# Sixteen attention units as one pipeline, with the batch element's other work placed between their steps

## The chip, the cores and the metric

One Trainium2 chip, one NeuronCore of it. The metric is the device time of one execution of the whole kernel in microseconds (us), as the median of several runs. A kernel here is written instruction by instruction for five engines: TensorE (PE), VectorE (DVE), ScalarE (ACT), GpSimd (POOL) and SyncE (SP). Each engine works through its own list in order and waits on semaphores that the others raise.

## The reference, cut to what matters

The input x is 8 batch elements x 512 tokens x 256 channels. The kernel computes a mixture-of-experts layer, an attention layer and the same mixture-of-experts layer again, each behind a layer norm, each added to x:

```
x = x + 0.5 * ffn(layernorm(x))            # 8 experts, the best 2 of each token
x = x + attention(layernorm(x))            # 16 heads of 16 channels
x = x + 0.5 * ffn(layernorm(x))

qkv  = x @ W_qkv + b_qkv                   # per head: q, k, v
attn = softmax(q @ k.T / sqrt(16))         # 512 x 512 per head
out  = concat(attn @ v) @ W_out + b_out
```

The change is in the attention layer, with small edits where the second expert layer begins.

## The kernel before, in words

The kernel has three parts in time. The first expert layer writes x1 (x after that layer) to HBM. The attention layer takes the 8 batch elements one after another and also does the routing (norm, gate logits, best two experts, row numbers) for the second expert layer. The second expert layer sorts the rows by expert through HBM and works through 72 tiles of 128 rows. Both expert layers are the same code (`expert_engines`).

A batch element b is cut into two halves of 8 heads, so there are 16 **units** U = 2b + c. A unit has three kinds of work:

- **Maxima** (`pe_max_tile`, L798): 32 products of 128 queries by 512 keys, each into one PSUM bank. DVE reduces two neighbouring banks at once to the row maxima (L959, 1,024 columns in, 2 out), so 16 reductions a unit. PE turns the maxima round (L890), ACT negates them and sends them by two small DMAs (L927, L931) into a spare row of the stacked q, so that the score products come out with the maximum taken off.
- **Scores** (L861): 32 products, keys by queries, in two banks (4 and 5) by turns. ACT takes exp of each (L909), and the product with step s waits for the exp of step s-2.
- **PV** (`pe_pv`, L809): the exps times v, in four pairs a unit, then the copy of the heads' sums (L902), their transposes (`pe_heads`, L817) and the division by the sums (`dve_normalise`, L942 and L945).

The q and k of a unit are stored as **stacks** (`qst`, `kst`): each is split into a high and a low part in `act_prep` and `dve_prep` (L729, L708), the parts go to HBM by `sp_parts` (L770, L772; four stores of 256 KB for each half), and `sp_stack` (L784, L789) loads them back into the rows of the stacks by 14 DMAs. Both are in SP's list. There are three stack buffers, one buffer `part` for the split tiles, which both halves share, and one HBM buffer for each half.

The function `attention` sets the order for all engines. Its `turn` for element b is:

```
unit(before, 1, (b, 0, ubuf(b, 0)), None, after)
if after is not None:
    prep(after, before)
project(before, after)
unit(b, 0, (b, 1, ubuf(b, 1)), before, None)
```

One `unit` call computes the scores of one unit while it computes the maxima of the next, three tiles ahead (`LEAD = 3`). Between the two unit calls stand, by themselves, `prep` of the next element (layer norm transposes L328, products for q and k L749, for v L757) and `project` of the element before (transposes L1005, products L1022, addition to x L1032). The routing of the element before (`pe_norm`, `pe_logits` L354, `pe_ranks`, and on DVE `dve_top2` to `dve_slots`, L380 to L444) is spread over the second unit. Before the first turn stand `prep(0)`, the maxima of unit 0 without scores, and `prep(1)`.

## Time and profile before

| | us |
|---|---|
| median of 3 runs | 1481.51 |
| lowest and highest | 1481.11 and 1484.35 |
| the profiled execution, its own time | 1477.67 |
| its span, first to last instruction | 1475.6 |
| PE busy | 1273.3 (86%) |
| DVE busy | 778.9 (53%) |
| ACT busy | 495.5 (34%) |
| POOL busy | 410.1 (28%) |

The span is the profiled execution's stretch from the first to the last instruction; some 2 us lie around it. The shares are means over three parts that have different limits: the expert layers stand at roughly 110 to 420 us and 1170 to 1475 us, the attention layer between them. A matmul's end in the profile is modelled, so that in a row of matmuls each seems to last until after the next has begun; the distance between two starts says what one costs, and a PE that waits a little between short matmuls still counts as busy.

### The profile page before, as it was taken

The page shows a single profiled execution, that of the slowest core. Times are in us where ns is not written, and L with a number is a line of the kernel's source. Part 1 is how long each engine was busy: PE and PEld are TensorE (multiplying, and loading weights), DVE is VectorE, ACT ScalarE, POOL GpSimd, SP SyncE. Part 2 cuts the span into 40 slices and gives each one's busy share as a digit, 9 for nine tenths or more (in the row PEclk, how much of TensorE's full clock was granted, in tenths as well). Part 3 has the DMA queues.
Part 4 walks back from the last instruction along what each step waited for, and adds up shares of the span by engine and source line. Part 5 has one row for each costly group of instructions (what it writes and reads, how often), then busy time and mean ns, then how long its engine had stood idle before and what let it go on. Part 6 is the DMA issues. An engine that isn't in the chain of part 4 may idle for free.

```text
span 1475.6 us, 22578 instructions
## 1 busy us (share of the span) xinstructions
PE 1273.3 (86%) x5748; PEld 799.7 (54%) x5749; DVE 778.9 (53%) x2038; ACT 495.5 (34%) x931; POOL 410.1 (28%) x328
## 2 busy tenths in 40 slices
PE   4536999999956799898998989898886499999997
PEld 4434666666633445454454545454443266666665
DVE  6672333333324666767677676768652433333333
ACT  3001222222200264545545454546553022222221
POOL 3776333333330000201102021202020333333333
PEclk9999999999976799999999999999999599999999
DMA  9743444443327444323344444333200333444433
GB/s 332 270 130 79 65 65 64 65 64 64 62 36 158 77 82 78 107 68 77 91 87 102 101 102 101 91 81 80 54 30 15 91 62 65 64 65 64 65 64 43
DMA packets 102884, 127.68 MB, mean 87 GB/s; under 512 B 16288, under 2 KB 75680, under 8 KB 102560
## 3 DMA queue, kind: packets, MB, share of 16 engines
q1 hardware_dynamic: 73808, 89.08, 24.5%
q0 software_dynamic: 27456, 36.46, 15.3%
q10 hardware_dynamic: 1552, 1.34, 0.4%
q8 instruction: 30, 0.49, 0.1%
q14 instruction: 38, 0.31, 0.1%
HBM read 64.83 MB, written 63.87 MB: 87 GB/s over the span
## 4 chain that ended last, share of the span: by engine, by line
PE 72%; DVE 10%; POOL 5%; issue 5%; DMA 4%; ACT 2%; SPq 1%; ACTq 0%; DVEq 0%; POOLq 0%
PE ps L584 17%; PE ps L602 17%; PE ps L861 7%; PE ps L798 7%; PE ps L809 5%; PE ps L593 4%; DVE mx L959 4%; POOL xs_lists L454 4%; PE ps L749 4%; PE ps L575 2%; DMA qst<-mT 2%; PE ps L1022 2%; PE ps L757 2%; PE ps L328 2%; DVE parts L312 2%
## 5 line engine op out<-in xcount | busy, mean ns | idle before, releaser
L959 DVE TENSOR_REDUCE mx<-ps 128x2 f32<-128x1024 f32 x256 | 307.6, 1220 | 97.1 <-PE ps L798 96.9
L909 ACT ACTIVATE probs<-ps 128x512 f32<-128x512 f32 x512 | 284.0, 597 | 217.3 <-PE ps L861 208.5
L584 PE MATMUL ps<-w1s,xT 128*128 x576 | 275.0, 600 | 0.4 <-issue 0.3
L798 PE MATMUL ps<-kst,qst 128*128 128x512 f32 x512 | 227.7, 462 | 52.1 <-DVE mx L959 20.1
L602 PE MATMUL ps<-w2s,osb 128*128 x1152 | 272.2, 379 | 0.0
L861 PE MATMUL ps<-qst,kst 128*128 128x512 f32 x512 | 224.3, 443 | 9.2 <-ACT probs L909 7.8
L602 PEld LDWEIGHTS ps<-w2s,osb 128*128 128x128 f32 x1152 | 207.8, 190 | 22.4
L629 DVE COPY osb<-ps 128x512 f32<-128x512 f32 x144 | 99.6, 692 | 211.0 <-PE ps L593 211.0
L798 PEld LDWEIGHTS ps<-kst,qst 128*128 128x128 f32 x512 | 100.8, 202 | 151.2 <-DVE mx L959 82.1
L670 POOL DMA_INDIRECT out<-attn,tidx x72 | 111.9, 1555 | 191.9 <-DMA out<-attn,tidx 174.4
L670 POOL DMA_INDIRECT x_after_ffn<-attn,tidx x72 | 111.5, 1548 | 181.9 <-DMA x_after_ffn<-attn,tidx 170.4
L322 POOL TENSOR_TENSOR rstd<-veps,mhalf 128x4 f32<-128x4 f32 x24 | 24.7, 1031 | 466.8 <-DVE veps L297 466.7
L620 ACT ACTIVATE parts<-ps 128x512 f32<-128x512 f32 x144 | 86.1, 598 | 202.2 <-PE ps L584 202.2
L615 ACT COPY xT<-ps 128x256 f32<-128x256 f32 x144 | 53.6, 373 | 289.9 <-PE ps L575 289.8
L639 DVE TENSOR_SCALAR attn<-ps,wrow 128x256 f32<-128x256 f32 x144 | 69.7, 484 | 153.4 <-PE ps L602 153.4
L861 PEld LDWEIGHTS ps<-qst,kst 128*128 128x128 f32 x512 | 99.6, 195 | 75.4 <-ACT probs L909 59.1
L584 PEld LDWEIGHTS ps<-w1s,xT 128*128 128x128 f32 x576 | 99.7, 193 | 71.6 <-issue 71.5
L809 PE MATMUL ps<-probs,vs 128*17 128x512 f32 x1024 | 123.0, 598 | 0.6
L593 PEld LDWEIGHTS ps<-ident,parts 128*128 128x128 f32 x576 | 72.0, 141 | 75.1 <-issue 74.9
L454 POOL DMA_INDIRECT xs_lists<-parts,slot x64 | 62.9, 982 | 175.4 <-DVE slot L444 137.6
L575 PE MATMUL ps<-ident,parts 128*128 128x128 f32 x288 | 56.4, 278 | 36.9 <-DMA parts<-xs_lists 36.9
L593 PE MATMUL ps<-ident,parts 128*128 128x128 f32 x576 | 86.4, 273 | 0.0
(133 smaller groups left out, 1040.8 us busy)
## 6 DMA issues: line engine op xcount, KB each, us to landing
parts<-xs_lists SPq DMA_DIRECT2D x144, 130.0 KB, 2.1
qk_parts<-parts SPq DMA_DIRECT2D x64, 256.0 KB, 4.3
qst<-qk_parts SPq DMA_DIRECT2D x96, 128.0 KB, 4.1
kst<-qk_parts SPq DMA_DIRECT2D x96, 128.0 KB, 6.5
x<-in_L_attn_X SPq DMA_DIRECT2D x8, 512.0 KB, 5.2
w1s<-in_L_ffn_W SPq DMA_DIRECT2D x8, 512.0 KB, 7.5
w2s<-in_L_ffn_W SPq DMA_DIRECT2D x8, 512.0 KB, 8.5
x_after_ffn<-x SPq DMA_DIRECT2D x8, 512.0 KB, 6.7
```

Of the source, the lines that this page charges most:

```text
L454: nc.gpsimd.indirect_dma_start(out=xs_dram[:, :], out_offset=bass.IndirectOffsetOnAxis(ap=slots_of(r, b)[:, i, k:k + 1], axis=0), in_=xn[: ...
L584: mm = nc.tensor.matmul(ps[:, 2 + w, :], xsT[:, w, c * P:(c + 1) * P], w1s[:, ds(e, 1), c:c + 1, :].rearrange("p a b f -> p (a b f)"), sta ...
L593: mm = nc.tensor.transpose(ps[:, 4 + w, c * P:(c + 1) * P], hid[:, w, c * P:(c + 1) * P], ident[:])
L602: mm = nc.tensor.matmul(ps[:, 6 + w, 0:D], hidT[:, w, c * P:(c + 1) * P], w2s[:, ds(e, 1), c:c + 1, :].rearrange("p a b f -> p (a b f)"), ...
L620: nc.scalar.activation(hid[:, w, :], ps[:, 2 + w, :], ACT.Relu).then_inc(q.relu, 1)
L629: nc.vector.tensor_copy(hidT[:, w, :], ps[:, 4 + w, :]).then_inc(q.hT, 1)
L670: nc.gpsimd.indirect_dma_start(out=total[:, :], out_offset=bass.IndirectOffsetOnAxis(ap=tidx[:, j:j + 1], axis=0), in_=ysb[:, j % 4, :], i ...
L798: return nc.tensor.matmul(ps[:, s % 4, :], qst[:, u3, pair, qt * P:(qt + 1) * P], kst[:, u3, 2 * pair + par, :], start=True, stop=True)
L809: mm = nc.tensor.matmul(ps[32 * hh:32 * hh + VW, O_BANK, :], vs[:, vbuf(b), kt, h, :], probs[:, (32 * ubuf(b, c) + 4 * m + hh) % PSLOTS, : ...
L861: nc.tensor.matmul(ps[:, 4 + s % 2, :], kst[:, ubuf(b, c), 2 * pair + par, kt * P:(kt + 1) * P], qst[:, ubuf(b, c), pair, :], start=True, ...
L909: nc.scalar.activation(probs[:, (32 * ubuf(b, c) + s) % PSLOTS, :], ps[:, 4 + s % 2, :], ACT.Exp, scale=LOGIT_SCALE).then_inc(s_exp, 1)
L959: nc.vector.tensor_reduce(dst, ps[:, bk:bk + 2, :].unsqueeze(2), AXX, ALU.max).then_inc(s_red, 1)
```

## The change

The function `attention` and its `prep`, `unit` and `project` are replaced by one loop over U = -1 to 15 with 32 steps s in each pass, the same loop on every engine. In step s of pass U, PE computes the maxima tile s + 8 of unit U + 1 (which from s = 24 on is tile s - 24 of unit U + 2) and the score tile s of unit U. Everything else is a small piece (a lump) behind a numbered step:

```diff
+        def pe_unit(eng, U):
+            pr, vv, pj, rt = prepared(U), valued(U), projected(U), routed(U)
+            for s in range(32):
+                V, t = divmod(32 * (U + 1) + s + LEAD, 32)
+                if V < NU:
+                    pe_max(eng, V, t)
+                if s == 25 and U + 1 < NU:
+                    pe_max_row(eng, U + 1)
+                if scored:
+                    pe_score(eng, U, s)
+                    if s in (10, 18, 26):
+                        for m in (0, 1):
+                            pe_pv(eng, U, (s - 10) // 4 + m)
...
+                if pj is not None:
+                    if s == 10:
...
+                        pe_attnT(eng, pj, 0, T_BANK)
+                    if s == 11:
+                        pe_attnT(eng, pj, 1, A_BANK)
+                    if s in (13, 14):
+                        pe_project(eng, pj, s - 13, T_BANK)
+                    if s in (16, 17):
+                        pe_project(eng, pj, s - 14, A_BANK)
...
+                    if s in (15, 16):
+                        eng.wait_ge(npr.ev0, pr + 1)
+                        eng.wait_ge(npr.ev1, pr + 1)
+                        pe_qk(eng, 0, 0, s - 15, A_BANK)
```

An odd pass prepares an element (`pr`: norm, q and k) and routes one (`rt`); an even pass makes the v products (`vv`), projects the element before (`pj`) and begins its routing up to the gate logits. The rest of the change:

- **Maxima one bank at a time.** Three banks (0, 1, 2) are a ring for the maxima tiles; DVE reduces each tile by itself, 128x512 to 128x1, so 32 reductions a unit. The scores keep banks 4 and 5, PV keeps bank 6, and all lumps share banks 3 (`A_BANK`) and 7 (`T_BANK`).

```diff
+            nc.vector.tensor_reduce(mx[:, U % 2, col:col + 1], ps[:, max_bank(U, s), :], AXX, ALU.max
+                                    ).then_inc(s_red, 1)
```

- **Work moved from DVE to ACT** inside the loop: the rows of both layer norms (`act_rows`), the second chunk of their transposes (`act_norm_chunk`) and the second copy of the transposed heads (`act_attnT`).
- **Buffers.** The split tiles of the two halves have a buffer each (`part`, `part2`), the first two elements have others in `probs`, HBM has a buffer for each half of even and odd elements, the norm rows have their own places (`xn_n`, `xn_r`). Part of them lies in the `w2s` weights of the last five experts, which SP loads again (5 x 512 KB) near the end of the attention layer:

```diff
+            all_sent(eng, r1, B - 2)
+            for e in range(E - KEPT_OUT, E):
+                eng.dma_start(w2s[:, e:e + 1], w2_rows[:, e:e + 1]).then_inc(s_w, 16)
+            sp_result(eng, B - 1)
```

- **SP's list.** `sp_stack` for unit U + 2 is issued at the start of pass U, behind the last score of unit U - 1; x1 of the element after next is loaded in the even pass, behind the result's store and ACT's norm rows.
- **Beginning.** x1 of elements 0 and 1 is loaded at once and both are prepared (`pe_first` and its like) before the first maxima; the k rows of the first stack are issued from ACT:

```diff
+                if b == 0:
+                    eng.wait_ge(s_part, STORES)
+                    stack_k(eng, 0, 0)
```

What this does to the order is seen best at three places. The first is PE between the scores of an element's second unit and of the next element's first one, before the change (L890 the maxima's turn, L809 PV, L328 norm transposes, L817 and L1005 transposes of the heads, L749 q and k, L757 v, L1022 the projection, L798 maxima, L861 scores):

```order
L890 MATMUL ps<-ident,mx 32x128
L809 MATMUL ps<-probs,vs 17x512 x8
L328 MATMUL ps<-ident,parts 128x128 x8
L817 MATMUL ps<-ident,osb 128x128 x4
L749 MATMUL ps<-xT,wqkv 128x512 x4
L757 MATMUL ps<-wqkv,xT 128x256 x4
L1005 MATMUL ps<-ident,attn 128x128 x8
L749 MATMUL ps<-xT,wqkv 128x512 x4
L757 MATMUL ps<-wqkv,xT 128x256 x4
L1022 MATMUL ps<-wout,osb 128x256 x8
L798 MATMUL ps<-kst,qst 128x512 x4
L861 MATMUL ps<-qst,kst 128x512
```

and the same engine in the middle of an even pass of the changed kernel (L837 maxima, L873 scores, L893 PV, L927 transposes of the heads, L939 the projection), steps 10 to 14:

```order
L893 MATMUL ps<-probs,vs 17x512 x8
L927 MATMUL ps<-ident,attn 128x128 x4
L837 MATMUL ps<-kst,qst 128x512
L873 MATMUL ps<-qst,kst 128x512
L927 MATMUL ps<-ident,attn 128x128 x4
L837 MATMUL ps<-kst,qst 128x512
L873 MATMUL ps<-qst,kst 128x512
L837 MATMUL ps<-kst,qst 128x512
L873 MATMUL ps<-qst,kst 128x512
L939 MATMUL ps<-wout,osb 128x256 x2
L837 MATMUL ps<-kst,qst 128x512
L873 MATMUL ps<-qst,kst 128x512
```

The transposes and the projection stood in a block with no score product between them; now one or two score steps stand between any two of their pieces, and ACT has exps to do in between.

The second place is DVE in the routing of an element, before the change (L380 to L389 the best two experts, L394 to L400 the one-hot rows, L407 the counts, L959 the reductions of the maxima):

```order
L380 COPY lg<-ps 128x32
L384 MAX m<-lg 128x8 x4
L388 MAX_INDEX i<-m,lg 128x8 x4
L389 TENSOR_TENSOR gap<-m 128x4
L959 TENSOR_REDUCE mx<-ps 128x2
L394 CAST i8f<-i 128x8
L396 TENSOR_TENSOR oh<-i8f,e_f 128x64
L400 TENSOR_TENSOR both<-oh 128x32
L959 TENSOR_REDUCE mx<-ps 128x2
L407 TENSOR_TENSOR cum<-cum,both 128x8 x4
```

and in the first steps of an odd pass after it (the same work in L386 to L406, L862 the reductions, L294 the statistics of the next element's norm):

```order
L294 BN_STATS stats<-x 128x6 x2
L862 TENSOR_REDUCE mx<-ps 128x1
L386 COPY lg<-ps 128x32
L390 MAX m<-lg 128x8 x4
L394 MAX_INDEX i<-m,lg 128x8 x4
L395 TENSOR_TENSOR gap<-m 128x4
L862 TENSOR_REDUCE mx<-ps 128x1
L294 BN_STATS stats<-x 128x6
L862 TENSOR_REDUCE mx<-ps 128x1
L400 CAST i8f<-i 128x8
L402 TENSOR_TENSOR oh<-i8f,e_f 128x64
L406 TENSOR_TENSOR both<-oh 128x32
```

A reduction of 128x1 now stands behind each step in place of one of 128x2 behind every second, and the statistics of the next element and the routing of an earlier one have come into the same steps.

The third place is the beginning of the attention layer. SP's list before:

```order
L1177 DMA x<-x_after_ffn 128x4x256
L770 DMA qk_parts<-parts 128x512
L772 DMA qk_parts<-parts 128x512
L770 DMA qk_parts<-parts 128x512
L772 DMA qk_parts<-parts 128x512
L784 DMA qst<-qk_parts 16x4x512 x6
L784 DMA kst<-qk_parts 16x4x512 x6
L789 DMA qst<-xs_lists 1x16x128 x2
```

and ACT's list after (L729 copies of the norm's transposes, L754 the high parts of q and k, L802 the k rows of the first stack, L850 and L854 the first maxima's row):

```order
L729 COPY xT<-ps 128x512 x2
L754 ACTIVATE parts<-ps,bcol 128x512 x2
L754 ACTIVATE w2s<-ps,bcol 128x512 x2
L802 DMA kst<-qk_parts 16x4x512 x6
L729 COPY xT<-ps 128x512 x2
L754 ACTIVATE probs<-ps,bcol 128x512 x4
L850 ACTIVATE mT<-ps 32x128
L854 DMA qst<-mT 1x16x128 x2
```

The six k loads of the first stack have left SP's list for ACT's, where they stand ahead of the copies of element 1's norm, and both elements are prepared before ACT's first maxima row.

## Rows read from the trace of the kernel before

**Rows 1.** Busy time by stretch: stretch and its length, each engine's busy time, clock, DMA.

```profile
508.42:580.93 72.51, 67.61 (x320) 34.80 (x319) 48.91 (x61) 41.55 (x76) 3.38 (x2) 0.98 0.41 77
826.00:907.92 81.92, 74.68 (x368) 41.58 (x367) 57.94 (x110) 42.31 (x78) 12.18 (x11) 0.98 0.42 92
989.83:1059.78 69.95, 62.35 (x327) 33.22 (x326) 50.35 (x90) 38.95 (x73) 8.75 (x9) 1.00 0.35 76
1059.78:1129.13 69.35, 59.40 (x293) 29.04 (x294) 30.78 (x73) 38.49 (x72) 8.79 (x9) 0.95 0.07 24
```

**Rows 2.** Timeline of PE, one turn: start, duration, instruction, [idle before, releaser].

```profile
865.90 0.50 PE L798 MATMUL ps<-kst,qst 128*128 128x512 f32 x1 [3.07 <-DMA qst<-mT]
...
873.56 1.91 PE L809 MATMUL ps<-probs,vs 128*17 128x512 f32 x16
875.40 0.50 PE L798 MATMUL ps<-kst,qst 128*128 128x512 f32 x1
...
878.54 0.40 PE L798 MATMUL ps<-kst,qst 128*128 128x512 f32 x1
...
879.01 0.40 PE L798 MATMUL ps<-kst,qst 128*128 128x512 f32 x1
...
896.48 3.67 PE L749 MATMUL ps<-xT,wqkv 128*128 128x512 f32 x8 [0.44 <-DVE xT L338]
899.99 1.89 PE L757 MATMUL ps<-wqkv,xT 128*128 128x256 f32 x8
901.72 1.04 PE L1005 MATMUL ps<-ident,attn 128*128 128x128 f32 x8
...
907.75 3.62 PE L1022 MATMUL ps<-wout,osb 128*128 128x256 f32 x16
...
930.84 1.85 PE L354 MATMUL ps<-wg,xT 128*128 128x8 f32 x16
```

**Rows 3.** Timeline of ACT in the same turn.

```profile
860.53 0.25 ACT L927 ACTIVATE mT<-ps 32x128 fp32r<-32x128 f32 x1
...
882.92 3.46 ACT L909 ACTIVATE probs<-ps 128x512 f32<-128x512 f32 x6 [1.90 <-PE ps L861]
...
902.35 0.59 ACT L1010 COPY osb<-ps 128x512 f32<-128x512 f32 x1 [1.47 <-PE ps L1005]
```

**Rows 4.** Timeline of DVE in the same turn.

```profile
850.85 0.19 DVE L380 COPY lg<-ps 128x32 f32<-128x32 f32 x1 [0.69 <-PE ps L354]
...
852.25 1.22 DVE L959 TENSOR_REDUCE mx<-ps 128x2 f32<-128x1024 f32 x1
853.38 0.16 DVE L394 CAST i8f<-i 128x8 f32<-128x8 uint32 x1
...
855.88 0.17 DVE L414 TENSOR_SCALAR gden<-gexp 128x4 f32<-128x4 f32 x1
...
880.48 0.42 DVE L288 BATCH_NORM_STATS2 stats<-x 128x6 f32<-128x256 f32 x1
...
893.02 1.38 DVE L312 TENSOR_SCALAR parts<-x,rstd,nmr 128x256 f32<-128x256 f32 x4
```

**Rows 5.** Chain that ended last, in order of time: start, length, what.

```profile
472.15 6.17 DMA x<-x_after_ffn
...
1095.37 1.97 DMA qst<-mT
```

**Rows 6.** Costliest groups of the page: a copy of 256 columns on ACT.

```profile
L615 ACT COPY xT<-ps 128x256 f32<-128x256 f32 x144 | 53.6, 373 | 289.9 <-PE ps L575 289.8
```

**Rows 7.** Timeline of PE before the first scores.

```profile
439.73 5.87 PE L749 MATMUL ps<-xT,wqkv 128*128 128x512 f32 x8 [0.88 <-DVE xT L338]
...
462.01 2.04 PE L798 MATMUL ps<-kst,qst 128*128 128x512 f32 x4 [9.53 <-DMA qst<-xs_lists]
...
486.93 0.40 PE L890 MATMUL ps<-ident,mx 128*32 128x128 f32 x1 [1.69 <-DVE mx L959]
...
508.42 0.40 PE L861 MATMUL ps<-qst,kst 128*128 128x512 f32 x1
```

More of the change, by code:

```diff
@@ L245, in macaron_kernel @@
         s_spare = sem("spare_tile_written")
-        s_x1 = sem("x1_loaded")
+        s_x1 = [sem(f"x1_loaded{n}") for n in range(3)]
         s_res = sem("residual_placed")
@@ L761, in macaron_kernel, with pe_qk, pe_v @@
-        LOADS = 16 * 14
+        def pe_qk(eng, c, n, k, bank):
+            mm = nc.tensor.matmul(ps[:, bank, :], wqkv[:, k, n, P * c:P * c + P], xT[:, k, :],
+                                  start=(k == 0), stop=(k == DC - 1))
+            if k == DC - 1:
+                mm.then_inc(s_qk, 1)
+        def pe_v(eng, i, bank):
+            for k in range(DC):
+                mm = nc.tensor.matmul(ps[:, bank, (i % 2) * D:(i % 2) * D + D], xT[:, k, i * P:(i + 1) * P],
+                                      wqkv[:, k, 2, :], start=(k == 0), stop=(k == DC - 1))
+            if i % 2:
+                mm.then_inc(s_v, 1)
@@ new lines, in act_attnT, with pe_project @@
+        def act_attnT(eng, b, c, bank):
+            eng.wait_ge(s_ptr, 2 * b + c + 1)
+            nc.scalar.copy(osb[:, c, :], ps[:, bank, :]).then_inc((s_pev0, s_pev1)[c], 1)
+        def pe_project(eng, b, i, bank):
+            if i == 0:
+                eng.wait_ge(s_pev0, b + 1)
+                eng.wait_ge(s_pev1, b + 1)
+            for k in range(DC):
+                mm = nc.tensor.matmul(ps[:, bank, (i % 2) * D:(i % 2) * D + D], osb[:, k, i * P:(i + 1) * P],
+                                      wout[:, k, :], start=(k == 0), stop=(k == DC - 1))
+            if i % 2:
+                mm.then_inc(s_prj, 1)
@@ new lines, in sp_result, with sp_unit @@
+        def sp_result(eng, b):
+            eng.wait_ge(s_x2, 2 * b + 2)
+            eng.dma_start(out_tok[:, b * TPB:b * TPB + TPB, :],
+                          x[:, xbuf(b) * TPB:xbuf(b) * TPB + TPB, :]).then_inc(s_res, 16)
+        def sp_unit(eng, U):
+            pr, pj = prepared(U), projected(U)
+            if 1 <= U and U + 2 < NU:
+                sp_stack(eng, (U + 2) // 2, U % 2)
+            if pr is not None:
+                for c in range(2):
+                    sp_parts(eng, pr, c)
+            if pj is not None:
+                sp_result(eng, pj)
+            if U % 2 == 0 and (U + 4) // 2 < B:
+                sp_load(eng, (U + 4) // 2)
@@ L1197, in _ @@
             apart(eng)
-            load(0)
+            for b in range(2):
+                sp_load(eng, b)
             eng.wait_ge(s_qzero, 1)
             eng.wait_ge(s_kones, 2)
-            attention(eng, prep, unit, project)
+            sp_first(eng)
+            for U in UNITS:
+                sp_unit(eng, U)
+            all_sent(eng, r1, B - 2)
+            for e in range(E - KEPT_OUT, E):
+                eng.dma_start(w2s[:, e:e + 1], w2_rows[:, e:e + 1]).then_inc(s_w, 16)
+            sp_result(eng, B - 1)
             e1[0](eng)
@@ L1241, in _ @@
             e0[4](eng, x1_dram)
[L1243 to L1251 removed]
+            pool_first(eng)
+            for U in UNITS:
+                pool_unit(eng, U)
+            pool_norm(eng, r1.norm, B - 1)
+            pool_send(eng, r1, B - 1, xn_p)
             eng.wait_ge(s_res, 16 * B)
```

872 lines of the change are left out of this document (484 added, 388 removed).

## The prediction, made before the changed kernel was run

> **What bounds the kernel now.** I read the page's slices first: PE is full in both expert layers and is not in the attention part between them, which is what the change can reach. Then I cut that part at the projections, which the trace shows eight times, and read busy time by stretch [rows 1]. From the first score at 508.42 the stretches are 72.5 us (units 0 and 1), five equal turns of (989.83 - 580.93) / 5 = 81.8 us with two units each, 70.0 us (no preparation left) and 69.35 us. In a turn PE counts as busy for 74.7 of 81.9 us, DVE for 57.9, ACT for 42.3. So PE is nearest to the bound, but its busy time is inflated, since a matmul's modelled end lies beyond the next start.
>
> What PE must do in a turn comes from distances between starts [rows 2]. A maximum and a score together cost 879.01 - 878.54 = 0.47 us, and a turn has 64: 30.1. A pair of PV pieces costs 875.40 - 873.56 = 1.84, eight of them 14.7. Half of q and k costs 899.99 - 896.48 = 3.5, both 7.0; half of v 901.72 - 899.99 = 1.73, both 3.5. By duration, at most: heads' transposes 1.04, projection 3.6, logits 1.85, eight transposes for each of two norms 2.1, four heads' turns of four transposes 2.1. The sum is 66 us (ranks and the maxima's turn, a few tenths, lie inside the rounding of the durations). A turn thus loses 16 us to waits. One kind is in the row of 3.07 us idle, PE waiting for the maxima's small DMA [rows 2]; others stand around preparation and projection, where each PE step waits for ACT's and DVE's copy of the one before; and in score stretches ACT's exps set the pace, six in 3.46, so (3.46 - 0.60) / 5 = 0.57 us a step [rows 3] against PE's 0.47.
>
> **The change part by part.** All against the profiled execution's own 1477.7 us.
>
> *Steady pairs.* PE's 66 us stay. What goes are the waits in the block, since score steps now stand between its pieces. What I expect to remain or to come, per pair of passes:
>
> 1. The maxima's row. From the end of ACT's negation at 860.78 to PE's start at 865.90 it took 5.1 us [rows 2, 3]; where the queues were quiet the DMA's own piece is 1.97 [rows 5], so with the first issue some 2.5. In an odd pass PE has from step 25 to the next step 0 seven steps (3.3), a PV pair (1.84) and a heads' turn (0.5), 5.6 us; ACT is through two exps, a copy and the negation after 2.4, so 7.5 us against 5.6. The stores of the new q and k run just then, so I take the slow value: 1.9 us. An even pass has a norm and the logits as well, and I take 0.4. Bounds 0 and 2.3, taken 2.3.
> 2. DVE in steps 0 to 7 of an odd pass. A reduction now has 512 columns. 1,024 cost 853.38 - 852.25 = 1.13 us from start to start [rows 4], so one costs between half of it, 0.57, and all of it, 1.13; as the cost of DVE's other work follows its columns (four rows of 256 in 1.38, 0.35 each [rows 4]) I take 0.60. Eight are 4.8. To them come best-two 852.25 - 850.85 = 1.40, one-hot rows and counts 855.88 - 853.38 - 1.13 = 1.37, four statistics at 0.34 to 0.42 (1.5), an aggregate at about one statistic (0.5), together 9.6 us. PE reaches step 10 after ten steps (4.7), a PV pair, a heads' turn and the ranks, 7.4 us, and needs the reduction of step 7 there, which ends some 0.4 behind its own tile. It loses 2.6.
> 3. x1 of the next element is loaded only after ACT's norm rows of step 25 and needs 6.17 us [rows 5], which is about PE's way to the next step 0. DVE's statistics wait there with all reductions behind them: 0.5, between 0 and 2.
> 4. The projection at step 13 waits for two copies of 0.59 [rows 3] that stand between exps: 1.0.
> 5. Steps without a lump run at ACT's 0.57 after the first two: about 24 of 64, 0.1 each, 2.4.
> 6. The q and k products wait for the norm's copies: 0.5.
>
> Together 9.3, so a pair takes **75.3 us** for 81.8, and five of them save **32.5**. Without the sixth and half of the first, second and fifth a pair takes 69; if the waits only change places it stays at 82.
>
> DVE's whole work does not bind: 57.9 in a turn, plus 64 x 0.60 - 32 x 1.13 = 2.2, less two sets of norm rows (2 x 1.38) and three copies of about 0.7 that go to ACT, makes some 55. ACT's 42.3 grow by those copies and by eight rows at 0.37 (a copy of 256 columns [rows 6]) to about 47. Both are under 75.
>
> *Beginning.* Before, the first maxima start at 462.01, end at 486.93 (the turned row), and scores start at 508.42, after the preparation of element 1 [rows 7]. Now both preparations come first. PE's first product at 439.73 is not earlier; eight products there take 5.87 where a warm PE needs 3.5 [rows 2, 7], so the first element's products end near 439.73 + 7.0 + 2.4 + 3.5 = 452.6, the second's, after transposes and copies (2.2), near 465.3, with DVE's last v at 466. Thirty-two reductions at 0.60 take 19.2, the row with its DMA 5 to 6: scores from **491** for 508.4, **17.4** saved. The k loads on ACT bring nothing to this sum, since the first stack lands ahead of 466 in either case; their issue on ACT (six at about 0.5) is hidden behind the products of v.
>
> *Units 0 and 1.* Unit 0 has no lumps but PV, so DVE's 0.60 sets ten steps and ACT and DVE most others, 24.5 us, and PE enters it after 25 us at low load; after the idle stretch before 439.73 eight products took 5.87 for 3.5 [rows 2, 7], and I add 2.5 for the same here. Unit 1 with a preparation but no routing takes PE 31.5 and 4.5 of waits. Together 63 for 72.5 [rows 1], **9.5** saved.
>
> *Last units.* Units 12 and 13: 37.2 and, without preparation, 26.3, so 63.5 for 70.0, **6.5** saved. Units 14 and 15 to the last projection: 31, then 24.5 with ACT's exps in the lead, then 6 as before, 61.5 for 69.35, **7.9** saved.
>
> *The rest.* Behind the last projection the same chain stands; its cost does not change. The five weight blocks (2.6 MB) are issued during unit 15 and have over 50 us until they are read. SP's stores and loads move less than the queues carried before: the stacks for unit U + 2 are issued by about step 5 and needed at step 24. I cost both at nothing; without that cover a late stack would stop PE at step 24.
>
> Sum: 32.5 + 17.4 + 9.5 + 6.5 + 7.9 = 73.8, so 1477.7 - 73.8 = 1403.9 on the profiled execution's own time. The median of the runs, 1481.51, stands 3.8 above it; from the median the forecast is **1407.7**.
>
> **Rivals.**
>
> - *The lumps hide all but a few waits* (pair 69). For it: PE would have 66 us of work in 69, and the reductions have three banks in place of two. Against it: ACT's two score banks still tie each score to the exp two steps earlier [rows 3]. Five pairs and the odd and even passes beside them (about six pairs in all) gain 6 x 6.3 more: 1370.
> - *The waits change places* (pair 82). Every lump goes through two banks, 3 and 7, and through ACT and DVE in order; a copy that stands behind an exp, a late x1 and the maxima's row may cost in 64 steps what the block cost in one place. Beginning and last units still gain about 35 in all: 1446.
> - *The reductions do not shrink with their columns.* If a reduction of 512 costs what one of 1,024 did, 1.13, DVE needs 64 x 1.13 + 17 = 89 us a pair and binds: 14 more on each of five pairs, 17 on the first maxima, 30 on units 0, 1 and 12 to 14, so about 1407 + 117 = 1524, slower. It decides from about 1.0 us a reduction on. Against it speaks the 0.35 for rows of 256 columns [rows 4]. The Trainium skill, VectorE: DVE Perf Modes, section on the TRN2 errata, says that a fixed latency is paid by each instruction, so that one large tile pays it once and many small ones each time; its table gives 120 cycles plus the columns at 0.96 GHz from PSUM, an estimate of 0.66 us for 512 columns. By that value the sum would be about 3 us worse, 1411, and this rival falls; the row's 1.22 us for 1,024 agrees with its 1.19.
>
> **How the numbers follow.** The forecast, pair between 72 and 79, has 0.68; full hiding 0.12; waits that change places 0.14; reductions that do not shrink 0.03; no change in practice 0.01; other losses 0.02. The predicted time is that of the first. The range reaches from the full hiding, 1370, to the waits that change places, 1446, which takes in the bounds of the maxima's row and of x1. A measurement of this kernel can tell 0.2% (3 us) from no change. Faster 0.95, same 0.015, slower 0.035.
>
> **What would show it.** Right: first score near 491; distance of the projections near 75 us; PE waits of 1 to 3 us at step 0 of the passes for the maxima's row and near the start of odd passes for DVE; a reduction of 128x512 starting 0.60 after the one before. Wrong: reductions above 0.9 us; projections 80 us apart with PE waiting in most steps; a wait for a stack at step 24; the clock of the attention stretches below the 0.98 of [rows 1].

## The result, and the profile after

The changed kernel takes 1417.3 us (median of 4 runs, 1415.72 to 1418.47) against 1481.97 us of the kernel before, measured beside it (1481.11 to 1484.35): ratio 0.956, 95% interval 0.9544 to 0.9577. The forecast was 1407.7, range 1370 to 1446. The profiled execution has a span of 1414.7 us and an own time of 1416.5; the sum of the prediction for such an execution was 1403.9, so 12.6 us are to be explained.

First the page: share by engine, and the costliest groups of the attention part.

```profile
PE 1259.7 (89%) x5748; PEld 795.2 (56%) x5749; DVE 763.6 (54%) x2220; ACT 525.1 (37%) x1005; POOL 410.1 (29%) x328
...
L862 DVE TENSOR_REDUCE mx<-ps 128x1 f32<-128x512 f32 x512 | 333.0, 683 | 130.1 <-PE ps L837 128.5
...
L837 PE MATMUL ps<-kst,qst 128*128 128x512 f32 x512 | 255.3, 509 | 9.0 <-DVE mx L862 5.7
L873 PE MATMUL ps<-qst,kst 128*128 128x512 f32 x512 | 217.3, 427 | 7.1 <-ACT probs L880 6.4
```

PE is busy for 13.6 us less than before although its products are the same, and the share is up by 3 points. (A PE that waits a little between short matmuls counts as busy, and the mean granted clock of the profiled execution is 0.966 for 0.956 before; how much of the 13.6 each of them makes is not shown.) Second the waits of PE (what waited, for whom, us in total, times, longest), before from 480 to 1140 us:

```profile
PE ps L798 <- DMA qst<-mT: 19.5, 7, 3.1
PE ps L798 <- DVE mx L959: 18.9, 53, 3.0
PE ps L328 <- DVE parts L312: 12.6, 8, 5.8
PE ps L861 <- ACT probs L909: 7.8, 26, 0.5
```

and after from 480 to 1110 us, without the lines of the second expert layer and of the routing just ahead of it:

```profile
...
PE ps L873 <- ACT probs L880: 6.4, 18, 1.1
PE ps L939 <- ACT osb L932: 6.1, 7, 0.9
...
PE ps L837 <- DVE mx L862: 5.1, 12, 0.9
...
PE ps L843 <- DVE mx L862: 2.2, 7, 1.1
```

The wait for the maxima's DMA [rows 2] is gone from the list, that for the reductions has fallen from 20.6 (18.9, and 1.7 for the first unit's turned row [rows 7]) to 7.3, and a wait of the projection for ACT's copies has come. Third the busy time by stretch (columns as in [rows 1]); a stretch here runs from the first score of a pass to that of the next, the first two being the maxima before the scores and pass 0:

```profile
466.00:490.63 24.63, 22.76 (x42) 9.98 (x43) 23.95 (x40) 0.27 (x1) 1.85 (x1) 0.67 0.80 171
490.63:517.07 26.44, 26.44 (x118) 13.47 (x118) 20.35 (x35) 18.02 (x34) 0.00 (x0) 0.92 0.37 64
517.07:551.53 34.46, 34.33 (x162) 17.16 (x162) 25.79 (x50) 24.15 (x46) 3.40 (x2) 1.00 0.48 108
854.20:892.72 38.52, 36.67 (x203) 22.91 (x202) 26.70 (x52) 22.85 (x44) 1.04 (x1) 1.00 0.42 77
892.72:929.49 36.77, 35.24 (x167) 17.60 (x165) 28.88 (x80) 23.63 (x46) 11.16 (x10) 1.00 0.54 123
967.97:996.53 28.56, 28.07 (x142) 13.54 (x141) 23.68 (x66) 18.73 (x36) 7.76 (x8) 1.00 0.43 86
996.53:1033.18 36.65, 32.91 (x178) 19.18 (x176) 20.16 (x42) 22.61 (x44) 1.04 (x1) 0.97 0.05 15
1033.18:1062.00 28.82, 25.45 (x109) 8.95 (x109) 5.30 (x35) 17.69 (x34) 7.75 (x8) 0.86 0.30 97
```

The first score stands at 490.63. Passes 10 and 11 are a pair: 38.52 + 36.77 = 75.29 us for 81.8 before; the mean of the five pairs is 75.6. The last two passes are not where the forecast had them. By the prediction's own parts:

| stretch | forecast | after |
|---|---|---|
| first score at | 491 | 490.63 |
| passes 0 and 1 | 63 | 60.9 |
| passes 2 to 11, five pairs (551.53 to 929.49) | 376.5 | 377.96 |
| passes 12 and 13 (929.49 to 996.53) | 63.5 | 67.04 |
| pass 14 to the last projection at 1068.48 | 61.5 | 71.95 |
| last projection to the end | 346.5 | 346.2 |

The differences are -0.4, -2.1, +1.5, +3.5, +10.5 and -0.3, together 12.7. So the steady part and the beginning came as forecast, and the miss lies in the last four passes.

Timeline of PE in passes 10 and 11 (start, us, instruction, idle before and releaser): the two places where a steady pair still waits longest, and the turn from one pass to the next.

```profile
870.61 1.10 PE L939 MATMUL ps<-wout,osb 128*128 128x256 f32 x4 [0.87 <-ACT osb L932]
...
883.37 0.27 PE L843 MATMUL ps<-ident,mx 128*32 128x128 f32 x1 [0.19 <-DVE mx L862]
...
890.62 1.92 PE L360 MATMUL ps<-wg,xT 128*128 128x8 f32 x16
892.40 0.48 PE L837 MATMUL ps<-kst,qst 128*128 128x512 f32 x1
892.72 0.40 PE L873 MATMUL ps<-qst,kst 128*128 128x512 f32 x1
...
900.62 0.50 PE L837 MATMUL ps<-kst,qst 128*128 128x512 f32 x1 [0.89 <-DVE mx L862]
```

and of ACT and DVE around the maxima's row:

```profile
883.45 1.09 ACT L724 ACTIVATE w2s<-x,nmr,rstd 128x256 f32<-128x256 f32 x2 [0.35 <-DVE nmr L718]
...
886.38 0.25 ACT L850 ACTIVATE mT<-ps 32x128 fp32r<-32x128 f32 x1
886.66 1.17 ACTq L854 DMA_DIRECT2D qst<-mT  x2
```

```profile
881.94 1.28 DVE L862 TENSOR_REDUCE mx<-ps 128x1 f32<-128x512 f32 x2
```

ACT issues the row's DMAs from 886.66, and the score that needs them starts at 892.72 with no wait. Two reductions of 512 columns take 1.28 us, one lasts 683 ns, so the second starts 0.60 behind the first.

### The profile page after: what moved, and what is told of

It is laid out like the page before. It is cut to its first block, busy times and chain, and to the rows that moved or that the text cites. A ratio compares the mean times of both kernels' runs of the same rounds, so it can differ in the third digit from the quotient of the medians.

```text
span 1414.7 us, 22863 instructions
## 1 busy us (share of the span) xinstructions
PE 1259.7 (89%) x5748; PEld 795.2 (56%) x5749; DVE 763.6 (54%) x2220; ACT 525.1 (37%) x1005; POOL 410.1 (29%) x328
## 4 chain that ended last, share of the span: by engine, by line
PE 74%; DVE 8%; ACT 5%; issue 5%; POOL 5%; DMA 1%; ACTq 1%; SPq 0%; DVEq 0%; POOLq 0%
PE ps L587 18%; PE ps L605 17%; PE ps L873 7%; PE ps L837 7%; PE ps L893 6%; PE ps L596 4%; POOL xs_lists L457 4%; PE ps L738 4%; DVE mx L862 4%; PE ps L578 2%; ACT probs L880 2%; PE ps L939 2%; PE ps L745 2%; PE ps L360 2%; ACT w2s L724 1%
## 5 line engine op out<-in xcount | busy, mean ns | idle before, releaser
L862 DVE TENSOR_REDUCE mx<-ps 128x1 f32<-128x512 f32 x512 | 333.0, 683 | 130.1 <-PE ps L837 128.5
L880 ACT ACTIVATE probs<-ps 128x512 f32<-128x512 f32 x512 | 293.6, 602 | 209.0 <-PE ps L873 202.3
L837 PE MATMUL ps<-kst,qst 128*128 128x512 f32 x512 | 255.3, 509 | 9.0 <-DVE mx L862 5.7
L873 PE MATMUL ps<-qst,kst 128*128 128x512 f32 x512 | 217.3, 427 | 7.1 <-ACT probs L880 6.4
L328 POOL TENSOR_TENSOR rstd<-veps,mhalf 128x4 f32<-128x4 f32 x24 | 24.7, 1028 | 464.5 <-DVE veps L303 464.3
L837 PEld LDWEIGHTS ps<-kst,qst 128*128 128x128 f32 x512 | 100.0, 196 | 89.4 <-DVE mx L862 48.1
L873 PEld LDWEIGHTS ps<-qst,kst 128*128 128x128 f32 x512 | 97.7, 192 | 72.1 <-ACT probs L880 55.1
L893 PE MATMUL ps<-probs,vs 128*17 128x512 f32 x1024 | 125.3, 608 | 0.0
L596 PEld LDWEIGHTS ps<-ident,parts 128*128 128x128 f32 x576 | 72.0, 141 | 75.1 <-issue 74.9
L578 PE MATMUL ps<-ident,parts 128*128 128x128 f32 x288 | 56.6, 279 | 37.8 <-DMA parts<-xs_lists 37.8
L457 POOL DMA_INDIRECT xs_lists<-w2s,slot x56 | 54.4, 971 | 87.0 <-DVE slot L447 60.2
```

Source lines behind the costliest of these rows:

```text
L457: nc.gpsimd.indirect_dma_start(out=xs_dram[:, :], out_offset=bass.IndirectOffsetOnAxis(ap=slots_of(r, b)[:, i, k:k + 1], axis=0), in_=xn[: ...
L596: mm = nc.tensor.transpose(ps[:, 4 + w, c * P:(c + 1) * P], hid[:, w, c * P:(c + 1) * P], ident[:])
L837: nc.tensor.matmul(ps[:, max_bank(U, s), :], qst[:, ubuf(U), pair, qt * P:(qt + 1) * P], kst[:, ubuf(U), 2 * pair + par, :], start=True, s ...
L862: nc.vector.tensor_reduce(mx[:, U % 2, col:col + 1], ps[:, max_bank(U, s), :], AXX, ALU.max).then_inc(s_red, 1)
L873: nc.tensor.matmul(ps[:, 4 + s % 2, :], kst[:, ubuf(U), 2 * pair + par, kt * P:(kt + 1) * P], qst[:, ubuf(U), pair, :], start=True, stop=T ...
L880: nc.scalar.activation(probs[:, (32 * U + s) % PSLOTS, :], ps[:, 4 + s % 2, :], ACT.Exp, scale=LOGIT_SCALE).then_inc(s_exp, 1)
```

## The experiments

Every kernel below starts from the changed one. "After" is the changed kernel's 1417.3.

**The lead of the maxima.** The maxima stand three tiles ahead of the scores, as before the change, and the maxima's row goes to steps 30 and 31.

```diff
-        LEAD = 8
+        LEAD = 3
...
-                if s == 25 and U + 1 < NU:
+                if s == 33 - LEAD and U + 1 < NU:
```

> The changed kernel with the maxima only 3 tiles ahead of the scores instead of 8, so that the maxima's row is turned at step 30 (ACT: 31) instead of 25 (26); all else as it is. Theory A (what the steady passes gained is the small DMA of the maxima's row, which now lies under six steps): the DMA needs some 2.5 to 5 us behind ACT's negation and PE has 1.4 us of work left in an odd pass and 3.2 in an even one, so 4 to 8 us a pair of passes come back, with a slow clock behind the longer waits: 1447 to 1480 us. Rival B (the gain is that score steps stand between the pieces of preparation and projection): the row matters little, under 1426 us.

Measured: 1509.89 us, ratio to before 1.0193 (1.0168 to 1.0217), so slower than the kernel before. Rival B (under 1426) is out; theory A has the kind right but its price too low, since its range ends at 1480. In the list of PE's waits this line leads:

```profile
PE ps L873 <- DMA qst<-mT: 68.1, 15, 6.1
```

The timeline of PE at the turn from pass 10 to 11:

```profile
959.35 1.92 PE L360 MATMUL ps<-wg,xT 128*128 128x8 f32 x16
961.12 0.48 PE L837 MATMUL ps<-kst,qst 128*128 128x512 f32 x1
965.50 0.79 PE L873 MATMUL ps<-qst,kst 128*128 128x512 f32 x1 [3.89 <-DMA qst<-mT]
```

The busy time by stretch, first 6 us of pass 11 and then the rest of it:

```profile
965.50:971.50 6.00, 6.00 (x22) 2.21 (x23) 2.81 (x17) 1.79 (x3) 0.00 (x0) 0.55 1.02 135
971.50:1003.00 31.50, 30.45 (x141) 15.59 (x140) 23.85 (x59) 20.86 (x40) 11.18 (x10) 1.00 0.28 102
```

The wait comes back at every pass, some 4.5 us each, and behind it the granted clock is near its lower level for 6 us: the first three steps, to 971.6, take 6.1 us where pass 11 of the changed kernel needs 3.7. Both together are about the 14 us by which a pair is longer (44.25 + 45.25 = 89.5). The lead is worth 93 us here, more than the whole change: the new order without it is worse than the old one. In the old turn the block of preparation and projection stood behind one of the two rows and hid it, and only the other made PE wait, 3.07 us [rows 2]; here both do. The row also takes longer at this place: where the 14 loads of a stack are issued at the turn (the rows of units 1 to 13) its two DMAs land 3.5 to 5.1 us after their issue; for units 14 and 15, behind which no stack is loaded, 1.8 to 1.9. So the 93 us are the price of the short lead together with what it collides with.

**The lumps put together.** The lead stays; v, the projection, the norm's transposes and the q and k products stand in one place each.

```diff
-                    if s in (13, 14):
-                        pe_project(eng, pj, s - 13, T_BANK)
-                    if s in (16, 17):
-                        pe_project(eng, pj, s - 14, A_BANK)
+                    if s == 13:
+                        for i in range(TPB):
+                            pe_project(eng, pj, i, (T_BANK, A_BANK)[i // 2])
```

> The changed kernel with PE's lumps put together again: v at step 0, both transposes at step 10, the whole projection at step 13, both norm transposes at step 12, all q and k products at step 20 (ACT's and DVE's splits at step 20 as well). The maxima stay 8 tiles ahead. Rival B (spreading the lumps is what pays): most of the 6.5 us that a pair gained comes back, 1445 to 1460 us. Theory A: in the kernel before the block itself lost only some 2 us a pair, so 1417 to 1431 us.

Measured: 1447.37 us, ratio 0.9786 (0.9752 to 0.982), 30 us above after and in rival B's range; theory A's, 1417 to 1431, is missed. The edit also puts ACT's and DVE's splits of q and k into one step. PE's waits:

```profile
PE ps L873 <- ACT probs L880: 11.3, 31, 1.1
```

The timeline of PE at step 13 of pass 10, the whole projection in one place:

```profile
893.67 3.69 PE L939 MATMUL ps<-wout,osb 128*128 128x256 f32 x16 [1.05 <-ACT osb L932]
```

and of DVE there:

```profile
897.62 0.69 DVE L862 TENSOR_REDUCE mx<-ps 128x1 f32<-128x512 f32 x1 [4.50 <-PE ps L837]
```

Step 13 takes 5.3 us (and step 20 of an odd pass, with all of q and k, 7.45), and DVE stands idle for 4.5 us around the first; the steps between blocks then run at ACT's 0.57 to 0.62, while in the changed kernel a lump of 0.85 behind a score lets ACT and DVE catch up. Pairs take 79.8 to 81.9 us for 75.6. So both halves of the change count, lead and spreading, and their prices don't add: 93 and 30 us are each the loss when the other stays, for a gain of 65.

**The k loads of the first stack, back on SP.**

```diff
             stack_q(eng, 0, 0)
+            stack_k(eng, 0, 0)
...
-                if b == 0:
-                    eng.wait_ge(s_part, STORES)
-                    stack_k(eng, 0, 0)
```

> The changed kernel with the k loads of the first stack issued by SP behind the q loads, not by ACT. The prediction costed them at nothing, since the first maxima wait for the second element's v: 1415 to 1419 us. Rival (the loads on ACT bring the first stack forward, and the stores behind them on SP): 3 to 6 us slower.

Measured: 1418.64 us (0.9578, 0.9556 to 0.9601), the first score at 492.67 instead of 490.63. The prediction's nothing stands: at most 2 us, which the runs can't tell from none (in the other kernels here, alike up to this place, the first score stands between 490.6 and 492.4).

**The norm rows, back on DVE**, first those of the routing in even passes,

```diff
-                        act_rows(eng, r1.norm, pj, xn_r, (2 * (s - 24), 2 * (s - 24) + 1))
+                        dve_norm_rows(eng, r1.norm, pj, xn_r, (2 * (s - 24), 2 * (s - 24) + 1))
```

> The changed kernel with the norm rows of the routing (steps 24 and 25 of the even passes) made by DVE again, as before the change, not by ACT. Theory C (in steps 24 to 31 of an even pass ACT sets the pace: the four rows cost it 0.59 each, not the 0.37 of the prediction, beside eight exps, two copies and the row's DMA issue, while DVE has time): 1.5 to 2.5 us a pair less and as much in pass 14, 1398 to 1408 us. Rival D (DVE is what binds in the passes, and work moved off it is a gain): slower, 1420 us or more.

then also those of the preparation in odd passes (the same edit at steps 8 and 9):

> As the run with the routing's norm rows on DVE, and the rows of the prepared element (steps 8 and 9 of the odd passes) on DVE too. Theory D' (in steps 0 to 11 of an odd pass DVE is what PE waits for, so 1.4 us more work there is paid in full): about 1 us for each of six odd passes, 1419 to 1424 us. Rival C (ACT's dear rows are what holds PE there): not slower than the 1414.8 us of that run.

Measured: 1414.78 us (0.9548, 0.9525 to 0.9571) and 1421.28 us (0.9597, 0.9576 to 0.9618). An even pass falls from 38.5 only to 38.3, and its steps 24 and 25 stay at 1.36 and 0.96 us: there PE waits for the reductions, as in the changed kernel, not for ACT. Theory C's range, 1398 to 1408, and rival D's, from 1420, are both missed, and by the runs alone the 2.5 us are not clear of noise. In the profile the gain stands in pass 14, where 36.65 us at a clock of 0.97 become 34.20 at 1.00:

```profile
995.59:1029.79 34.20, 31.53 (x177) 18.01 (x176) 21.47 (x46) 20.76 (x40) 1.04 (x1) 1.00 0.05 17
```

With the other rows on DVE too, theory D' holds and rival C is out: odd passes rise from 36.8 to between 37.9 and 38.8 (37.9 to 38.0 where the clock is 1.00), since step 11 takes 2.59 instead of 1.44 us. So moving the rows to ACT pays in odd passes, where DVE has preparation and routing at once, costs 0.2 us in an even one and more in pass 14.

**The copies of the heads a step earlier.** Both transposes stand at step 10, ACT's copies at 10 and 11 instead of 11 and 12, so that the projection at step 13 finds them done.

```diff
                         pe_attnT(eng, pj, 0, T_BANK)
-                    if s == 11:
                         pe_attnT(eng, pj, 1, A_BANK)
...
-                    if s == 11:
+                    if s == 10:
                         act_attnT(eng, pj, 0, T_BANK)
-                    if s == 12:
+                    if s == 11:
                         act_attnT(eng, pj, 1, A_BANK)
```

> The changed kernel with the second transpose of the heads at step 10, behind the first, and ACT's two copies one step earlier (10 and 11). The term of the prediction says that the projection at step 13 waits 1.0 us for the second copy, which stands behind two exps; the trace shows 0.9 idle there in each of seven passes. If that wait is real it goes: 5 to 7 us less, 1410 to 1413 us. Rival (ACT is behind anyway and the wait turns up at the next exp): no change, 1416 to 1419 us.

Measured: 1417.98 us (1413.68 to 1420.87; 0.9563, 0.9537 to 0.9589): no gain, which is the rival's number. But its reason does not hold: the projection's wait for `osb` is gone from PE's list and an even pass takes 37.98 for 38.52. What ate it in the profiled execution (1420.87, the slowest of the four) stands at the beginning of the odd passes. The timeline of PE around the start of pass 9, with the logits (L360) ahead of it:

```profile
815.51 2.29 PE L360 MATMUL ps<-wg,xT 128*128 128x8 f32 x16
817.64 0.77 PE L837 MATMUL ps<-kst,qst 128*128 128x512 f32 x1
...
820.48 3.50 PE L893 MATMUL ps<-probs,vs 128*17 128x512 f32 x16
```

and the busy time by stretch, the logits, the first 6 us of pass 9 and the rest of it:

```profile
815.50:818.20 2.70, 2.69 (x17) 2.62 (x18) 0.13 (x1) 0.85 (x2) 0.00 (x0) 0.76 0.68 128
818.20:824.20 6.00, 6.00 (x23) 2.08 (x22) 4.06 (x20) 1.79 (x3) 0.00 (x0) 0.54 1.06 140
824.20:856.80 32.60, 31.55 (x144) 16.12 (x144) 24.88 (x60) 21.91 (x43) 11.18 (x10) 1.00 0.37 111
```

The granted clock falls to 0.54 for 6 us and the 16 PV products take 3.50 us for 1.91. In the changed kernel's profile the same place has a clock of 1.00 from 892.72 to 898. This comes and goes from pass to pass: of the six odd passes 3 to 13 it met two in the changed kernel's profile and all six in this one, where they are 0.65 to 1.9 us longer each, 6.7 in all; pass 15, which begins at the lower clock in both, is 2.5 us longer too. The other executions have no trace, but each has its mean granted clock: 0.957 to 0.963 here, 0.962 to 0.969 in the changed kernel.

**Four score banks in the last unit.** Pass 15 has no maxima, so their banks are free; the scores go through four banks and wait for the exp four steps back.

```diff
+        def score_bank(U, s):
+            return (4, 5, 0, 1)[s % 4] if U == NU - 1 else 4 + s % 2
...
+            if U == NU - 1 and s >= 4:
+                eng.wait_ge(s_exp, 32 * U + s - 3)
```

> The changed kernel with the scores of the last unit in four banks (4, 5 and two of the maxima's, which are free by then) instead of two. Theory E (the last unit, 28.8 us for the 24.5 of the prediction, is set by ACT, which runs dry behind each PV pair since only two scores can be ready): with four ready ACT goes on for two more exps in each of four PV pairs, 3 to 5 us less, 1412 to 1414 us. Rival F (the slow clock of PE sets it, with the granted clock at 0.86 there): under 1.5 us of change.

Measured: 1411.63 us (0.9525, 0.9501 to 0.955), 5.7 less than after, a little beyond the 3 to 5 of theory E; rival F (under 1.5) is out. The timeline of ACT in pass 15 of the changed kernel:

```profile
1038.84 0.60 ACT L880 ACTIVATE probs<-ps 128x512 f32<-128x512 f32 x1 [2.78 <-PE ps L873]
...
1045.54 4.64 ACT L880 ACTIVATE probs<-ps 128x512 f32<-128x512 f32 x8 [1.68 <-PE ps L873]
1051.85 1.09 ACT L880 ACTIVATE probs<-ps 128x512 f32<-128x512 f32 x2 [1.67 <-PE ps L873]
```

and of this one:

```profile
1047.75 4.03 ACT L887 ACTIVATE probs<-ps 128x512 f32<-128x512 f32 x8 [1.35 <-PE ps L880]
1052.67 1.08 ACT L887 ACTIVATE probs<-ps 128x512 f32<-128x512 f32 x2 [0.89 <-PE ps L880]
```

With two banks ACT has two scores to work on while PE does a PV lump, and then stands idle for 1.7 us (2.78 where the clock is low); with four it idles 0.9 to 1.35, and eight exps take 4.0 instead of 4.6 us. The lower clock is there in this execution too, and pass 15 is still 5.4 us shorter; its whole and its first 6 us:

```profile
1035.83:1059.25 23.42, 21.80 (x109) 8.80 (x109) 5.31 (x35) 15.60 (x32) 7.75 (x8) 0.88 0.13 47
1035.83:1041.83 6.00, 6.00 (x23) 2.13 (x24) 2.50 (x21) 1.76 (x4) 0.00 (x0) 0.54 0.01 3
```

**Together**, the edits of the rows in even passes, the copies and the banks; then the three pairs of them.

> The routing's rows on DVE, the copies one step earlier and four banks for the last unit, together. If the three act in different places they add: 2.5 + 6 + 4 us less than the changed kernel, about 1405 us. If the passes are held by something else that takes up the slack (DVE in steps 15 to 25): 1410 to 1414 us.

> Both edits of e4 (routing rows back on DVE) and e6 (heads' transposes and copies a step earlier), the last unit's banks as in the changed kernel. Alone, e4 took 2.5 us off the changed kernel's 1417.3 and e6 came out 0.7 above it. Theory H (the copies' edit is worth nothing by itself, its profiled run was disturbed on its own; the edits add): 1413 to 1416. Theory I (e6's edit is worth about 4 to 5 us, since e4, e6 and e8 together came to 1404.3, 13.0 below the changed kernel, while e4 and e8 alone make only 2.5 + 5.7 = 8.2): 1409 to 1412.5.

> e4 and e8 together, without e6. By theory H (e6's edit worth nothing; e4 and e8 help each other, because in the last unit ACT has neither rows nor a bank to wait for): 1403 to 1406, as the kernel with all three. By theory I (e4 and e8 only add, 2.5 + 5.7): 1407.5 to 1411.

> e6 and e8 together, without e4. By theory H: as e8 alone, 1410 to 1413.5. By theory I: 4 to 5 below e8 alone, 1406 to 1409.5. In both the wait of the projection for the copies of the heads (0.87 each, 7 times) is gone; under I it takes the even passes down by about 0.55 with no loss in the odd ones.

| edits | us | ratio to before, interval |
|---|---|---|
| rows, copies, banks | 1404.34 | 0.9484 (0.9462 to 0.9506) |
| rows, copies | 1412.71 | 0.9544 (0.9531 to 0.9557) |
| rows, banks | 1407.69 | 0.9513 (0.95 to 0.9526) |
| copies, banks | 1409.0 | 0.9536 (0.951 to 0.9562) |

All three together make the fastest kernel of this study, 13 us under the changed one. By pairs of kernels that differ in one edit, the rows bring 2.5, 5.3, 3.9 and 4.7 us, the banks 5.7, 7.1, 9.0 and 8.4, the copies -0.7, 2.1, 2.6 and 3.4. By the intervals each such difference is uncertain by 4 to 5 us, so they agree with plain addition, 4.1 + 7.5 + 1.9 = 13.5. (One of the five runs of copies and banks took 1418.72, which is why its ratio is above its median's.) By their medians theory H, by which the copies bring nothing, missed all three pairs, by 0.3 to 1.7 us, and theory I only the first, by 0.2; that is inside the noise, and the times alone do not decide between them. The profiles say more: the copies take 0.55 us off an even pass in every pair that differs in them (38.29 to 37.73 and 38.28 to 37.74 beside the rows, 38.5 to 37.97 beside the banks), in seven passes some 3.9 us; the banks take 5.4 to 8.8 us off pass 15, the rows 0.2 off an even pass and 1.3 to 2.4 off pass 14. Of the copies' 3.9 the times keep about 2. The mean granted clock of all executions is lower with the copies than without in each of the four pairs (0.9600 for 0.9647, 0.9630 for 0.9660, 0.9636 for 0.9665, 0.9655 for 0.9674), which over some 1,410 us is worth 3 to 7 us of PE at full speed, an estimate that bounds what the clock takes back. The busy time by stretch of the kernel with all three, passes 14 and 15:

```profile
993.37:1027.02 33.65, 31.78 (x177) 18.06 (x176) 21.38 (x46) 20.86 (x40) 1.04 (x1) 1.00 0.05 17
1027.02:1047.90 20.88, 19.26 (x110) 8.17 (x109) 5.31 (x35) 15.63 (x32) 7.77 (x8) 1.00 0.18 53
```

They take 33.65 + 20.9 us to the last score, against 36.65 + 28.8 in the changed kernel, and there the clock did not fall.

**The logits in halves**, on top of the earlier copies: eight of the 16 small products stay behind step 31, eight go behind step 0 of the odd pass.

```diff
-                        pe_logits(eng, r1, pj)
+                        pe_logits(eng, r1, pj, (0, 1))
+                if rt is not None and s == 0:
+                    pe_logits(eng, r1, rt, (2, 3))
```

> The edit of e6 (heads' transposes and copies a step earlier), and the 16 gate-logit products at the end of an even pass cut in two: those of tiles 0 and 1 stay behind step 31, those of tiles 2 and 3 go behind step 0 of the next pass. In e6's profile the granted clock fell inside the 16 small products (2.29 us for 1.8) and was 0.54 over the first 6 us of the odd pass; five of six such odd passes took 37.4 to 38.6 us, where undisturbed ones take 36.8. Theory J (the fall belongs to that row of small products, and hides e6's gain of some 0.55 us in each even pass): in halves the fall does not come, odd passes take 36.8 to 37.1 in the profile, even passes 37.8 to 38.0, median 1411 to 1414. Rival K (the fall comes from what stands before the logits, and the halves change nothing): odd passes of 37.4 to 38.6 remain, median 1416 to 1420. Rival L (PE and DVE lose in steps 0 to 7 of the odd pass, because the best two experts wait for the second half): odd passes all near 38, clock 1.00 there, median 1418 to 1423.

Measured: 1411.82 us (0.9531, 0.9513 to 0.9549), 6.2 less than with the copies alone, a difference that the intervals hardly clear. That is theory J's number, but only half for its reason; the times of rivals K and L are missed. Three of the six odd passes still meet the lower clock (38.48, 38.59 and 30.79 us), so it is not gone; nor is it shown that it falls less often, since the profiles of rows and copies, of all three edits and of copies and banks, with the logits in one row, met it in two, two and four. And where it does not fall, an even pass takes 37.07 for 37.98 (theory J had 37.8 to 38.0) and an odd one 36.95 for 36.77: a pair gains 0.7 us, because the second half of the logits runs while PE would wait for DVE anyway: the wait of 0.89 us ahead of step 8 of the odd pass falls to 0.40. This cut was not tried together with the fastest kernel.

Three parts of the change were not taken out by themselves: the reductions of one bank instead of two, the second buffers, and the preparation of both elements ahead of the first maxima. What each brings is not shown by a run; the trace has the first score 17.8 us earlier, and that is all that it says of the third.

## Why the prediction was right, and where it was wrong

The direction and the size were right, and so was the main part of the mechanism: PE's own work stays near 66 us a pair, and of the 16 us of waits about half go. But "what goes are the waits in the block" names only half of it. The longest wait of the old turn, for the maxima's row, stood outside the block; the kernel with the short lead shows that it went by the lead, and the kernel with the lumps together what the spreading brings. And that the steady pair, forecast at 75.3 us, is 75.29 is luck: terms 1 to 3 came to 1.6 us for 5.4, and waits that were not listed to 3.5. Worked out from the distances of the score products in passes 10 and 11, PE's own work is 66.7 us (forecast 66; a PV lump costs 2.04 from score to score, not 1.84), and the rest is:

| term of the pair | forecast | after |
|---|---|---|
| 1. maxima's row | 2.3 | 0 |
| 2. DVE in steps 0 to 7 of an odd pass | 2.6 | 1.6 |
| 3. x1 late | 0.5 | 0 |
| 4. projection waits for copies | 1.0 | 1.1 |
| 5. steps at ACT's pace | 2.4 | 1.8 |
| 6. q and k wait for the norm's copies | 0.5 | 0.4 |
| not listed: DVE late at steps 24 and 25 of an even pass | | 1.2 |
| not listed: rests around transposes and logits | | 2.3 |
| together | 9.3 | 8.4 |

(66.7 and 8.4 are 75.1, 0.2 short of the 75.29.)

- **Term 1** failed by its price in the odd pass. It took 5.1 us there from the end of the negation to the row's arrival, because "the stores of the new q and k run just then". They do, and the row is there 2.7 us behind the negation: its two DMAs in pass 11, issued at 925.3 and 925.9, landed within 2.4 us of their issue:

```profile
DMA to landing us min/median/max: 2.1/2.3/2.4
```

  The slow value does come, at the same step of the even passes, where x1 is loaded just ahead of the row; in pass 10 the two DMAs, issued at 886.7 and 887.2, took:

```profile
DMA to landing us min/median/max: 3.2/3.8/4.3
```

  That row is there 4.9 us behind the negation (3.6 to 5.0 over passes 2 to 10), but PE has a norm's transposes and the logits to do there, and comes to the score 1.2 us after the landing. So neither row makes PE wait, and the sign "PE waits of 1 to 3 us at step 0 of the passes" did not come. The prediction took the stores for what slows the row; the rows that were slow are those beside the loads of a stack, before the change and with the short lead, and beside x1.
- **Term 2** was right in kind (the wait of 0.89 us at 900.62) and its basis right in size: the reduction, taken at 0.60 against a whole 1.13, is 0.60. By the Trainium skill, VectorE: DVE Perf Modes, section on the TRN2 errata, the estimate was 0.66 us for one; the trace has 0.683 for one and 0.60 from start to start, so the rule agrees with the duration, and a row of reductions is cheaper than it.
- **Terms 4 to 6** came within 0.6 us each, and the run with the copies a step earlier, where an even pass is 0.54 us shorter, shows that term 4 is a wait for these copies, though only half of its 1.1 us came back.
- **ACT's norm rows** were taken at 0.37 us, from copies of 256 columns [rows 6]. They last 592 ns:

```profile
L724 ACT ACTIVATE w2s<-x,nmr,rstd 128x256 f32<-128x256 f32 x52 | 28.3, 592 | 10.0 <-DVE nmr L718 10.0
```

  That row of copies was the wrong neighbour: a copy has no scale and bias by partition, and it reads PSUM. The Trainium skill, ScalarE: Activation LUTs, section What ACT_TABLE_LOAD costs, gives 186 ns plus 0.833 ns a column, and some 93 ns more for each operand that holds one value per partition; for two of them and 256 columns that is an estimate of 0.585 us. The trace agrees, and the page would have mended the term. ACT was not the bound, so the rows cost little in a pair and most in pass 14, and the runs with the routing's rows on DVE put those at 2.5 to 5 us in all.
- **The last passes** are the term of the sum that was mis-sized, "31, then 24.5 with ACT's exps in the lead, then 6", 61.5 us for a measured 71.95. Pass 14 (36.65 for 31) was derived from pass 12 by taking off the v products and the maxima, without its waits: at its end PE has little but scores left and stands behind DVE and ACT (the turned row waits 1.09 us, a score 1.08). With the routing's rows on DVE that second wait is gone and the pass takes 34.20 (1.1 us of the difference is the step of the logits, which in the changed kernel met the lower clock, 3.48 for 2.35); what then remains above 31 no run takes apart, beyond the 1.3 us by which pass 12 itself was too short. For pass 15 (28.8 for 24.5) "ACT's exps in the lead" overlooked that with two banks ACT runs dry in each PV lump. And the clock fell from the end of pass 14 on:

```profile
1030.00:1038.30 8.30, 7.97 (x36) 4.20 (x35) 2.50 (x21) 2.80 (x6) 0.00 (x0) 0.59 0.01 2
```

  Four banks alone bring 5.4 us in pass 15 although the clock falls there as well; with the rows on DVE and the copies moved too, the clock did not fall and both passes are 10.9 us shorter, 3.0 of them in pass 14.
- **Passes 12 and 13**, 3.5 us too short: 26.3 for a pass without preparation, where the profile has 28.56. Four PV lumps at 2.04 are 0.8 of it, and most of its other steps stand at 0.57 to 0.62, the pace of ACT and DVE, since there are hardly any lumps between them. Pass 12 has 38.48 for 37.2.
- **Beginning**: 490.63 for 491. The k loads on ACT, the reload of the weights and the tail cost nothing, as said.
- **The rivals**: waits that change places would have made the pair 82; it took the loss of the lead to bring that, and more. Reductions that do not shrink fell with the 0.60, and the full hiding with the 8.4 us of waits that remain in a pair. Its price was added up wrongly: 66 us and the terms without the sixth and half of the first, second and fifth are 71.2, not 69, so that its 1370 should have been some 13 us higher. The result lies far from that end.

## What to carry to other kernels

A pipeline of this kind lives from two distances: how far ahead of its use a small DMA is issued, and how much other work stands between two pieces that go through another engine. Price each alone, by taking it out, since one of them here cost more than the whole change brings. And work out the last passes of a pipeline with their waits as carefully as the steady ones: what is left out there is also what covered them, and banks that fall free can take its place.

## What the runs showed of the hardware

- Behind a wait of 3.9 us at the end of a pass the granted clock was 0.55 over the next 6 us (of its two levels, 1.2 and 2.4 GHz, the lower one for most of it), so that a wait of about 4.5 us cost some 2.4 us more. The same fall, 0.54 over 6 us, came in some odd passes with no long wait ahead of it, only one of 0.25 us and then 16 products of 128x8 through which PE was busy. It met between none and all six of the odd passes in profiles of kernels that are alike in this place. What decides it stays open. It can take back, in part or in whole, what an edit saves elsewhere: the copies' edit saves 0.55 us in each of seven passes and brought between nothing and 3.4 us, with a mean clock that was 0.002 to 0.005 lower in all four pairs of kernels.
- The two small DMAs of a maxima's row (8 KB each) landed 1.8 to 1.9 us after their issue where the 16 DMA engines were busy for 0.03 of the time (before the change, at 892.8), 2.1 to 2.4 beside stores of q and k (after, at 925.3), 3.2 to 4.3 beside the load of x1 (after, at 886.7), and 3.7 to 4.5 beside the loads of a stack, with the engines busy throughout (before, at 860.8).
- A row of 256 columns with scale and bias by partition lasts 592 ns on ACT, as long as a copy of 512 columns there (`act_attnT`, L932, 592 in the mean of 14), while on DVE four such rows took 1.38 us before the change [rows 4].
